# A mixed-expert feed-forward stage: another order of GpSimd's DMA issues, and the output bias added by VectorE

### What does this kernel compute?

```python
def _L0_ffn_ref(hidden_states, W_router, W1, b1, Wo, bo, ln_gamma, ln_beta):
    ...
    x = hidden_states.reshape(-1, H)               # H = 1024
    expert_idx = jnp.argmax(x @ W_router, axis=-1) # E = 4
    h = jnp.einsum('th,ehi->tei', x, W1) + b1      # I = 4096
    h = jax.nn.gelu(h, approximate=False)
    onehot = jax.nn.one_hot(expert_idx, E, dtype=x.dtype)
    intermediate = jnp.einsum('te,tei->ti', onehot, h)
    y = intermediate @ Wo + bo + x
    y = _layer_norm(y, ln_gamma, ln_beta)
    return y.reshape(B, S, H)

x = x + _layernorm(_L0_attn_ref(_layernorm(x, axis=-1), ...), axis=-1)
x = x + _layernorm(_L0_ffn_ref(_layernorm(x, axis=-1), ...), axis=-1)
```

### What does the change do?

GpSimd issues chunks 0 to 3 of a block during the hidden stage of the block before, and takes the steps of the tile epilogues (`epilogue(j, part)`) one at a time between the chunks. VectorE forms residual times its norm plus bias in one full-width operation ahead of the wait for TensorE's output, and then adds the output from PSUM; the two bias matmuls of each tile are gone. The bias row is loaded broadcast over 128 partitions in float32.

```diff
     phe = contextlib.ExitStack()
     gam_b = sbuf(phe, "gam_b_s", [128, D], F32)
     bet_b = sbuf(phe, "bet_b_s", [128, D], F32)
+    bof_b = sbuf(phe, "bof_b_s", [128, D], F32)
...
-            def inverse_roots(j, tt):
-                for k in range(2):
-                    n = 2 * (TPB * j + tt) + k
-                    e.wait_ge(m_var, n + 1)
-                    e.tensor_scalar(vf[k][:, :], mw[k][:, 1:2], (1e-12, 1e-5)[k], None, ALU.add
-                                    ).then_inc(m_pch, 1)
-                    e.wait_ge(m_pch, n + 1)
-                    e.tensor_tensor(rr[k][:, :], vf[k][:, :], mhalf[:, :], ALU.pow).then_inc(m_rs, 1)
+            def inverse_root(j, tt, k):
+                n = 2 * (TPB * j + tt) + k
+                e.wait_ge(m_var, n + 1)
+                e.tensor_scalar(vf[k][:, :], mw[k][:, 1:2], (1e-12, 1e-5)[k], None, ALU.add).then_inc(m_pch, 1)
+                e.wait_ge(m_pch, n + 1)
+                e.tensor_tensor(rr[k][:, :], vf[k][:, :], mhalf[:, :], ALU.pow).then_inc(m_rs, 1)
...
+            def epilogue(j, part):
+
+                if j < 0:
+                    return
+                if part == 0:
+                    residual_in(j)
+                    inverse_root(j, 0, 0)
+                    inverse_root(j, 0, 1)
+                elif part < 3:
+                    inverse_root(j, 1, part - 1)
+                else:
+                    rows_out(j, part - 3)
+
             rows_in(0)
+            for q in range(4):
+                weights(0, q)
             for j in range(NB):
-                weights(j, 0)
-                weights(j, 1)
                 if j + 1 < NB:
                     rows_in(j + 1)
-                if j >= 2:
-                    residual_in(j - 2)
-                weights(j, 2)
-                weights(j, 3)
-                if j >= 2:
-                    inverse_roots(j - 2, 0)
+                epilogue(j - 2, 0)
                 weights(j, 4)
                 weights(j, 5)
-                if j >= 2:
-                    rows_out(j - 2, 0)
-                    inverse_roots(j - 2, 1)
+                epilogue(j - 2, 1)
                 weights(j, 6)
                 weights(j, 7)
-                if j >= 2:
-                    rows_out(j - 2, 1)
+                epilogue(j - 2, 2)
+                epilogue(j - 2, 3)
+                if j + 1 < NB:
+                    weights(j + 1, 0)
+                epilogue(j - 2, 4)
+                if j + 1 < NB:
+                    for q in range(1, 4):
+                        weights(j + 1, q)
             for j in (NB - 2, NB - 1):
-                residual_in(j)
-                for tt in range(TPB):
-                    inverse_roots(j, tt)
-                    rows_out(j, tt)
+                for part in range(5):
+                    epilogue(j, part)
...
                     for f in range(32):
                         for hf in range(2):
-                            e.matmul(ps_o[tt][:, hf*512:(hf+1)*512], hT[j % 2][:, f, tt*128:(tt+1)*128],
-                                     woS[:, f, hf*512:(hf+1)*512], start=(f == 0), stop=False)
-                    for hf in range(2):
-                        mm = e.matmul(ps_o[tt][:, hf*512:(hf+1)*512], ones_row[0:1, 0:128],
-                                      bof_sb[:, hf*512:(hf+1)*512], start=False, stop=True)
+                            mm = e.matmul(ps_o[tt][:, hf*512:(hf+1)*512], hT[j % 2][:, f, tt*128:(tt+1)*128],
+                                          woS[:, f, hf*512:(hf+1)*512], start=(f == 0), stop=(f == 31))
                     mm.then_inc(m_o, 1)
...
             def finish(j, tt):
                 n = TPB * j + tt
+                e.wait_ge(m_y1[tt], 16 * (j + 1))
+                ch.add(e.scalar_tensor_tensor(t2[:, :], y1g[tt][:, 0:D], y1g[tt][:, D:D+1], bof_b[:, :],
+                                              ALU.mult, ALU.add))
+                e.wait_ge(vch.sem, ch.n)
                 e.wait_ge(m_o, n + 1)
-                e.wait_ge(m_y1[tt], 16 * (j + 1))
                 for hf in range(2):
-                    a = e.scalar_tensor_tensor(t2[:, hf*512:(hf+1)*512], y1g[tt][:, hf*512:(hf+1)*512],
-                                               y1g[tt][:, D:D+1], ps_o[tt][:, hf*512:(hf+1)*512],
-                                               ALU.mult, ALU.add)
+                    a = e.tensor_tensor(t2[:, hf*512:(hf+1)*512], t2[:, hf*512:(hf+1)*512],
+                                        ps_o[tt][:, hf*512:(hf+1)*512], ALU.add)
                 a.then_inc(m_oc, 1)
                 e.wait_ge(m_oc, n + 1)
                 stats(0, t2)
```

More of the change, by code:

```diff
@@ L1111, in build_program @@
     pcol = sbuf(st_d, "pcol_s", [128, 1], F32)
-    bof_sb = sbuf(st_d, "bof_sb_s", [1, D], BF16)
     mhalf = sbuf(st_d, "mhalf_s", [128, 1], F32)
@@ L1216, in _ @@
             e.dma_start(wr_sb.ap(), wr_d.rearrange("(kc p) f -> p kc f", p=128)).then_inc(f_wr, 16)
-            e.dma_start(bof_sb[:, :], bof_d).then_inc(f_wr, 16)
             e.wait_ge(f_gi, 1)
@@ L1299, in _ @@
             mm.then_inc(f_row, 1)
-            e.wait_ge(f_wr, 32)
+            e.wait_ge(f_wr, 16)
             def transposes(t):
@@ L1685, in _ @@
             e.dma_start(bet_b[:, :], bet_d.partition_broadcast(128)).then_inc(m_cld, 16)
+            e.dma_start(bof_b[:, :], bof_d.partition_broadcast(128)).then_inc(m_cld, 16)
         @blk.gpsimd
@@ L1871, in finish @@
                 e.tensor_tensor(ot[tt][:, :], ot[tt][:, :], y1g[tt][:, 0:D], ALU.add).then_inc(m_out, 1)
-            e.wait_ge(m_cld, 32)
+            e.wait_ge(m_cld, 48)
             copy_rows(0)
```

### Where does the old version spend its time?

The page is one execution under the profiler, slowest core; times in us unless marked ns, Lnnn a source line. Parts: engine busy times, 40 slices in busy tenths (PEclk is TensorE's granted clock), DMA queues, the critical chain, the costliest instruction groups (busy, mean ns, idle before and its releaser), DMA issues. The chain is left out here.

```text
span 3458.7 us, 48537 instructions; the slowest of 8 cores (3399.6 to 3458.7 us)
## 1 busy us (share of the span) xinstructions
PE 2590.0 (75%) x16866; PEld 1557.5 (45%) x16866; DVE 1633.3 (47%) x2255; ACT 1004.1 (29%) x1342; POOL 1100.2 (32%) x1043
## 2 busy tenths in 40 slices
PE   3999998004898988989551333199999998999996
PEld 2455554003454555545321221166666566566662
DVE  4666664073566666666563653213233332332334
ACT  1455554002444444444311110033222122132230
POOL 1111111002466666666611222123223223233221
PEclk9999999556999999999875555599999999999998
DMA  6977774903554554545369940265545545456450
GB/s 153 243 215 208 227 209 107 110 14 88 138 145 123 142 146 119 153 113 153 85 128 209 242 123 38 74 220 175 203 143 203 175 159 189 165 170 195 145 187 13
DMA packets 148010, 522.91 MB, mean 151 GB/s; under 512 B 21706, under 2 KB 24506, under 8 KB 127292
## 3 DMA queue, kind: packets, MB, share of 16 engines
q0 software_dynamic: 54784, 273.66, 30.1%
q1 hardware_dynamic: 92988, 246.15, 23.6%
HBM read 492.49 MB, written 118.59 MB: 177 GB/s over the span
## 5 line engine op out<-in xcount | busy, mean ns | idle before, releaser
L1796 PE MATMUL ps_w<-tT_s,ring_w 128*128 128x256 bf16 x4864 | 556.6, 278 | 54.6 <-DMA ring_w<-w1b,idxW_s 50.0
L1796 PEld LDWEIGHTS ps_w<-tT_s,ring_w 128*128 128x128 bf16 x4864 | 481.0, 100 | 132.6 <-issue 69.5
L1771 ACT ACTIVATE hT_s<-ps_w,b1j_s 128x256 bf16<-128x256 f32 x608 | 285.9, 473 | 846.8 <-PE ps_w L1796 839.8
L1810 PE MATMUL ps_o<-woS_s,hT_s 128*128 128x512 bf16 x2432 | 531.3, 379 | 0.0
L887 PE MATMUL ps_s<-A_bf_s,xlT_s 128*128 128x400 bf16 x2048 | 393.4, 349 | 86.3 <-ACT S_s L840 80.9
L344 PE MATMUL ps_sc<-G_bf_s,xT_s 128*128 128x408 bf16 x2048 | 397.8, 337 | 4.9 <-ACT xT_s L287 4.8
L775 PE MATMUL ps_x<-P_s,xl_s 128*128 128x401 bf16 x2048 | 377.5, 337 | 15.6 <-DVE acc_s L961 10.2
L1810 PEld LDWEIGHTS ps_o<-woS_s,hT_s 128*128 128x128 bf16 x2432 | 235.5, 98 | 286.6 <-issue 8.5
L887 PEld LDWEIGHTS ps_s<-A_bf_s,xlT_s 128*128 128x128 bf16 x2048 | 205.8, 102 | 257.6 <-issue 132.8
L816 POOL TENSOR_TENSOR acc_s<-acc_s,sB_s 128x802 f32<-128x802 f32 x120 | 261.0, 2175 | 103.1 <-DVE acc_s L961 96.0
L922 DVE TENSOR_TENSOR gmax_s<-gmax_s,S_s 128x800 f32<-128x800 f32 x127 | 163.1, 1285 | 270.2 <-ACT S_s L840 224.3
(11 more groups left out here) (285 smaller groups left out, 2559.2 us busy)
## 6 DMA issues: line engine op xcount, KB each, us to landing
x_in<-x SPq DMA_DIRECT2D x128, 512.0 KB, 6.2
xi_s<-x SPq DMA_DIRECT2D x128, 512.0 KB, 4.9
xlnT<-xT_s SPq DMA_DIRECT2D x128, 256.0 KB
w1b<-w1p POOLq DMA_DIRECT2D x32, 1024.0 KB, 12.0
xlT_s<-xlnT SPq DMA_DIRECT2D x128, 256.0 KB, 4.4
y1x<-y1x_s SPq DMA_DIRECT2D x32, 514.0 KB, 10.1
xq_in<-xq SPq DMA_DIRECT2D x32, 512.0 KB
woS_s<-wof POOLq DMA_DIRECT2D x4, 2048.0 KB, 75.7
```

The costliest lines, as they stand in the source:

```text
L1771: e.activation(hT[j % 2][:, f, :], ps_w[n % 3][:, 0:BLK], AF.Gelu, bias=b1j[j % 2][:, f:f+1]).then_inc(m_gl, 1)
L1796: mm = e.matmul(ps_w[n % 3][:, 0:BLK], ring[c % RING][:, k, (f%4)*128:(f%4+1)*128], tT[j % 2][:, k, :], start=(k == 0), stop=(k == 7))
L1810: e.matmul(ps_o[tt][:, hf*512:(hf+1)*512], hT[j % 2][:, f, tt*128:(tt+1)*128], woS[:, f, hf*512:(hf+1)*512], start=(f == 0), stop=False)
```

### How fast was the old version?

| quantity | value |
|---|---|
| time, median of 3 runs | 3457.41 us |
| time of the profiled execution | 3460.36 us |
| span of the profiled core (the slowest) | 3458.7 us |
| spans of the 8 cores | 3399.6 to 3458.7 us |
| TensorE, share of the span busy | 75% |
| 2800 to 3000 us: TensorE busy, granted clock, DMA share | 185.24 us, 0.99, 0.52 |
| TensorE's waits for weight chunks in 2300 to 3340 us | 46.6 us, 22 waits, longest 2.9 us |
| ... for VectorE's copy of transposed rows, same stretch | 17.2 us, 17 waits |
| last matmul group, then the end | 3429.36 us, 3458.7 us |

### What did the forecast say?

The prediction took TensorE to bound the kernel where the change acts, a block taking about 63.3 us. It summed 3457 - 69 (chunk waits) - 20 (bias matmuls) + 4 to about 3372 us and forecast 3374 us, range 3355 to 3408 us.

### Faster or slower?

The kernel now needs 2.7% less time.

| | before | after |
|---|---|---|
| time, median | 3461.55 us (10 runs) | 3376.92 us (10 runs) |
| ratio of the undisturbed runs | | 0.9733, 95% interval 0.9703 to 0.9762 |
| span of the profiled (slowest) core | 3458.7 us, core 0 | 3344.9 us, core 3 |
| last stage, first indirect DMA to the end, mean of 8 cores | 1243.8 us | 1146.4 us |

What follows compares the result with a forecast made beforehand.

Steps and rivals of the forecast that it cites:

- Both late loads go out 5 to 7 us earlier: GpSimd, last stage: in the new order the loads of chunks 6 and 7 leave 5 to 7 us earlier, exceeding TensorE's waits.
- About 4.1 us in each of 17 blocks, 69 us: TensorE's hidden stage: ending the waits for chunks 6 and 7 saves about 4.1 us in each of 17 blocks, 69 us.
- The alternative offered with it: TensorE's waits for chunks: if the marked waits alone, 46.6 us, were all, the gain would be 47 us; no chance given.
- The DMA engines can keep pace: Weight loads: DMA keeps up with the earlier issue, as block 1, without epilogue, ran 216 matmuls in 23.74 us without stopping.
- The bias matmuls stand on the path: TensorE's output: the bias matmuls cost 0.53 us per tile, so removing them for 38 tiles gives 20 us.
- A cost of 3 to 4 us at the end: Kernel end: VectorE's added operation costs some 1.3 us for each of two tiles, output stores lie closer; 3 to 4 us lost.
- The early chunks of block 0 give 3 to 4 us back: Block 0: its earlier chunks give back about as much as the end loses, 3 to 4 us.
- TensorE's clock falls once its pauses are gone: TensorE, some 220 us at about half clock: costs about 110 us, ending near 3480 us; no separate chance given.
- the 4 us kept for small remaining waits: Sum's last term, plus 4 us: small waits may stay where output stores and chunks meet.

### Why was the prediction right, and where its steps missed?

Three terms are used below. A block's hidden stage is its 256 matmuls with `W1`. The "middle" of the last stage runs from TensorE's first `Wo` matmul to its last `W1` matmul, 17 blocks; what is ahead of it is the "start" and what is behind it the "tail". Lengths without a core are means of the 8 cores in one profile.

**The main cause of the measured outcome.** The kernel got faster because GpSimd no longer waits for VectorE's second variance of a tile while weight buffers stand free. Before, chunk 6 of a block was issued 17.8 us after the hidden stage began, after the change 11.4 us, and TensorE's waits for chunks went from 46.6 us in 22 waits (2300 to 3340 us of core 0) to none (2300 to 3250 us of core 3). With that one inverse root moved behind chunks 6 and 7, and nothing else changed, the middle fell from 1079.2 to 1003.5 us and the kernel to 3372 and 3374 us, from 3457 us on that chip. With chunks 0 to 3 issued a block ahead, and nothing else changed, the time stayed the same (ratio 0.9992, 0.9958 to 1.0025). The Trainium skill, "PSUM — Partial Sum Buffer", section "Engine vs sequencer instructions", states that GpSimd's queue is strictly first in, first out. This case's trace agrees: before, the load of chunk 6 had its buffer free near 2847.8 us and started at 2854.99 us, 0.17 us after the end of the root that stood ahead of it.

The wait is a round trip that GpSimd itself started late. In the kernel before, VectorE had the tile's first variance at 2840.35 us, GpSimd took its root only at 2847.49 us, behind two chunks and a store, and VectorE stood idle for 7.98 us until then; its work up to the second variance is the 5.44 us for which GpSimd waited next:

```profile
2840.35 0.21 DVE L1843 BATCH_NORM_AGGREGATE mw_s<-st_s 128x2 f32<-128x12 f32 x1
2847.49 0.23 POOL L1722 TENSOR_SCALAR vf_s<-mw_s 128x1 f32<-128x1 f32 x1
2848.54 0.81 DVE L1857 TENSOR_SCALAR t_s<-t_s,mw_s,rr_s 128x1024 f32<-128x1024 f32 x1 [7.98 <-POOL rr_s L1725]
2853.88 0.22 POOL L1722 TENSOR_SCALAR vf_s<-mw_s 128x1 f32<-128x1 f32 x1 [5.44 <-DVE mw_s L1843]
```

So taking the first root earlier might serve as well as taking the second one later; no run tried it.

**Both late loads go out 5 to 7 us earlier.** Right for chunk 6, 6.4 us earlier. Chunk 7 went out 4.2 us earlier (19.1 us after the hidden stage began before, 14.9 us after the change), as soon as its buffer was free, and that was enough.

**About 4.1 us in each of 17 blocks, 69 us.** The mechanism was right, the size too small. It holds for core 0, from whose trace it was read: with GpSimd's new order alone its middle fell from 1067.6 to 1001.5 us, 66 us. Over all cores it was 77 us, since others had waited longer: core 0's marked waits for chunks in the stage came to 50.0 us, core 4's to 69.9 us. The forecast generalized from one of the cores that waited least. The alternative offered with it, that the marked 46.6 us are all there is, falls: core 0's middle alone gained 66 us. Such a total leaves out short waits inside a group that the timeline shows as one piece, as where, with chunks 0 to 3 a block ahead and nothing else changed, 64 matmuls took 8.81 us, at 0.110 us each 7.0 us.

**The DMA engines can keep pace, since block 1, which has no tiles to finish, ran 216 matmuls without a stop.** Right: after the change six of the eight cores need 978 to 980 us for the middle, and the waits for chunks on any core are at most 2.2 us in the whole stage.

**The bias matmuls stand on the path, 38 tiles at 0.53 us, 20 us.** Right within the whole change: against the new order alone the middle is 21.4 us shorter for 34 tiles, 0.63 us each, and the stage, with its longer tail, 19.3 us. It was not an independent term, as the sum had it: with GpSimd's order left old, the same edit gave the kernel only 10 us (2 to 17). One row of bias was not cheap: the profile before gives a bias matmul of one row the same median, 0.379 us, as a full matmul with `Wo`. The Trainium skill, "TensorE: Matmul & The Clock Gate", section "Why this matters for your kernels", says that a single matmul over 32 rows takes as long as one over 128. No run here has one over 32 rows; the 0.379 us of the matmul over one row agrees with it.

**A cost of 3 to 4 us at the end, from the added operation on two tiles and from stores that lie closer together.** The size was right, its parts were not: the tail grew by 1.8 us though four bias pairs (2.1 us) had left it, 3.9 us in all. With the new order alone the tail was as long as before (86.9 us), so the stores cost nothing there. The timeline of VectorE after, at the last block's first tile (start us, length us, work, idle before):

```profile
3304.78 1.28 DVE L1853 SCALAR_TENSOR_TENSOR t_s<-y1g_s,bof_b_s 128x1024 f32<-128x1024 f32 x1 [7.29 <-DMA y1g_s<-y1x,permG_s]
3306.24 1.29 DVE L1858 TENSOR_TENSOR t_s<-t_s,ps_o 128x512 f32<-128x512 f32 x2 [0.17 <-DVE t_s L1853]
```

The first line is the added operation: in the steady state it runs while VectorE waits for TensorE, here it follows the late residual rows and delays what comes after by 1.46 us (3306.24 - 3304.78). It stands three times on the closing chain (at 3282.89, 3304.78 and 3318.95 us), not twice.

**The early chunks of block 0 give 3 to 4 us back.** This step missed for the whole change: the start of the stage got 0.7 us shorter. By themselves the early chunks gave about what was said, 3.0 us with nothing else changed, and 1.0 us in the new order alone (1.8 us in its second profile). What was left out stands on the side of the bias. From GpSimd's first row gather to TensorE's first transpose it was 6.9 us before. In the three profiles with early chunks and no bias edit it was 6.2 to 6.9 us, so the early chunks did not hold up the first rows. With the bias edit alone, whose first chunks are issued as before, it was 8.1 us, and after the whole change 8.3 us. What that edit adds there is the load of the bias row, broadcast to 128 partitions, which in the profile after was issued at 2193.8 us on core 0, beside the first gather at 2193.7 us. That this load delays the rows is the likely reason; it was not tested alone.

**TensorE's clock falls once its pauses are gone.** Given as the way to 3480 us; it did not happen. The granted clock in 2800 to 3000 us is 1.00 with 196.7 of 200 us busy, against 0.99 with 185.2 us. That is the 2.4 GHz level in both. The sign it was read from was misread: in slices 8 to 10 of the page, with 0.5 to 0.6 of the clock, TensorE was busy for 0, 0 and 4 tenths. It was an engine with little to do that had the low clock there, not a busy one.

**The sum.** 3372 us were added up and 3374 us forecast, against 3376.92 us measured as a median over all runs. That closeness is partly luck. By the ratio the gain is 92 us (82 to 103) where the sum had 85, and by the stage, as a mean of 8 cores, 97.4 us: the order took 78.1 us off it where its term had 69, the 4 us kept for small remaining waits were hardly needed, and only the start gave less than was thought. That the ratio shows less than the stage fits with core 0, which gained least: it was the last to finish in six of seven undisturbed runs after the change.

### What carries over to other kernels?

Where one engine issues the loads of another and also does small compute steps, write down for each step the time at which it becomes possible, and put no step ahead of a load whose buffer comes free earlier. The costly step here was 0.8 us of arithmetic; what cost was its 5.4 us of idle waiting ahead of two loads, in each of 17 blocks, for which a third engine, TensorE, then stood still. Look also at who released what the step waits for: here it was the same engine's previous small step, itself taken late. Find the one misplaced step first: issuing chunks 0 to 3 a block ahead left the time the same (ratio 0.9992) while it stood. And price two edits together as well as singly, because a saving on the busy engine can be eaten by a wait it still has to reach: the bias edit was worth 10 us with the old order and about 20 us with the new one.

### What had not been expected of the hardware

The waits for chunks were longer on some cores than on others, and it went by pairs. The two cores of a pair (0 and 1, 2 and 3, ...) go through the same stage at some distance in time. The middle runs from TensorE's first `Wo` matmul to its last `W1` matmul. For the two profiled kernels in which chunk 6 is issued late and the bias is still a matmul, the one before and the one with chunks 0 to 3 issued a block ahead and nothing else changed:

```
                        pair    came to the stage apart    middle of the stage, each core
before                  0, 1        33.2 us                1067.6   1071.0
before                  6, 7        21.7 us                1068.1   1071.8
chunks ahead alone      0, 1        16.1 us                1073.0   1067.2
chunks ahead alone      2, 3        12.4 us                1062.0   1075.8
before                  2, 3         8.0 us                1087.9   1086.6
chunks ahead alone      4, 5         6.4 us                1085.4   1095.7
chunks ahead alone      6, 7         2.7 us                1095.8   1102.2
before                  4, 5         2.2 us                1091.4   1088.9
```

A block took 63 us there. Pairs over 12 us apart needed 1062 to 1076 us, pairs within 8 us 1085 to 1102 us: in these eight pairs, two cores that go through the stage at nearly the same time needed some 20 us more. The Trainium skill, "HBM Reference", section "Specifications (TRN2)", states that the two cores of a pair share one memory domain's bandwidth, which would explain it. No run here held a pair at a chosen distance, so the cause is an inference. With the bias matmuls gone and the order left old, three pairs sort likewise: cores 0 and 1, 31.9 us apart, needed 1047 and 1050 us, which is the full gain; cores 2 and 3, 4.6 us apart, needed 1083 us, and cores 4 and 5, 8.1 us apart, 1074 us. Cores 6 and 7 do not fit: 13.0 us apart, they needed 1071 and 1065 us. After the whole change the middle is 978 to 987 us on every core, with pairs 4 to 13 us apart; it seems that loads issued as their buffers come free have the slack to hide the difference.
